# A transformer block on 32 sequences: the start of the kernel rewritten as a round of its own

**Profile.** One profiled execution on the slowest core, in us unless ns is written; L12 is line 12 of the kernel. 1 busy time (PEld: TensorE's weight loads), 2 busy tenths in 40 slices (PEclk: granted clock), 3 DMA queues, 4 the chain that ended last, 5 costly groups with the idle time before them and its releaser, 6 DMA issues.

```text
span 2105.1 us, 49457 instructions
## 1 busy us (share of the span) xinstructions
PE 1994.6 (95%) x16562; PEld 1413.4 (67%) x16562; DVE 1533.2 (73%) x5352; ACT 1379.7 (66%) x2753; POOL 1414.9 (67%) x2701
## 2 busy tenths in 40 slices
PE   2789999999999999999999999999999999999996
PEld 1447776777777677766777766667777666777765
DVE  6577777777777777777877777787777778777751
ACT  0257766677766667766667777666777766677762
POOL 3257766767766676776677777667777666777663
PEclk6699999999999999999999999999999999999997
DMA  4233333323333332333333333333233333323310
GB/s 101 71 88 100 113 106 92 92 81 97 101 113 102 91 91 86 88 110 111 91 93 95 89 90 113 106 92 92 84 95 100 113 98 93 91 88 89 100 43 29
DMA packets 190162, 195.77 MB, mean 93 GB/s; under 512 B 44058, under 2 KB 165018, under 8 KB 189850
## 3 DMA queue, kind: packets, MB, share of 16 engines
q1 hardware_dynamic: 183764, 175.81, 29.3%
q0 software_dynamic: 6144, 16.79, 2.7%
HBM read 37.85 MB, written 17.83 MB: 26 GB/s over the span
## 4 chain that ended last, share of the span: by engine, by line
PE 61%; POOL 13%; SPq 9%; issue 6%; DMA 4%; DVE 3%; ACT 2%; POOLq 0%; ACTq 0%; DVEq 0%
PE pv_bank L873 11%; PE st_bank L832 10%; PE acc_bank L961 9%; PE s_bank L855 9%; SPq L310 8%; PE ffn_bank L941 7%; PE front_bank L890 5%; PE front_bank L900 5%; POOL h_lo L440 4%; POOL parts L433 3%; POOL prob L427 3%; DMA q_aug<-m_parts 2%; POOL res L447 2%; PE front_bank L881 2%; PE acc_bank L914 1%
## 5 line engine op out<-in xcount | busy, mean ns | idle before, releaser
L611 DVE CUSTOM_DVE_ANT_0 s_bank<-s_bank,mask 128x512 f32<-128x512 f32 (+3 forms) x2048 | 961.5, 511 | 227.3 <-PE s_bank L855 223.1
L533 ACT ACTIVATE prob<-st_bank 128x512 f32<-128x512 f32 x1280 | 733.8, 598 | 223.8 <-PE st_bank L832 218.5
L427 POOL TENSOR_SCALAR_AFFINE_SELECT prob<-prob 128x256 f32<-128x256 f32 (+1 forms) x1280 | 457.9, 368 | 337.8 <-ACT prob L533 331.3
L832 PE MATMUL st_bank<-q_aug,k_aug 112*128 112x128 bf16 (+3 forms) x3584 | 508.2, 246 | 19.0 <-DMA q_aug<-m_parts 17.5
L855 PE MATMUL s_bank<-k_aug,q_aug 102*128 102x512 bf16 (+3 forms) x2048 | 491.9, 301 | 14.5 <-DVE row_max L611 9.6
L832 PEld LDWEIGHTS st_bank<-q_aug,k_aug 112*128 112x128 bf16 (+1 forms) x3584 | 231.7, 98 | 222.8 <-ACT prob L533 102.6
L440 POOL TENSOR_TENSOR h_lo<-h_full,h_hi 128x512 fp32r<-128x512 f32 x256 | 328.2, 1282 | 77.7 <-ACT h_hi L589 77.4
L873 PE MATMUL pv_bank<-prob,v_aug 128*32 128x512 f32 (+3 forms) x4096 | 356.1, 442 | 5.1 <-POOL prob L427 5.1
L941 PE MATMUL ffn_bank<-x2T_hi,w1T 128*128 128x256 f32 x1024 | 291.4, 317 | 2.4 <-ACT h_full L585 2.0
L611 DVE DVE_READ_ACCUMULATOR2_ANT row_max<- 128x1 f32 x2048 | 285.6, 139 | 0.7
L585 ACT ACTIVATE h_full<-ffn_bank,b_col 128x256 f32<-128x256 f32 x512 | 215.4, 474 | 94.1 <-PE ffn_bank L941 78.7
(11 more groups left out here) (113 smaller groups left out, 2853.5 us busy)
## 6 DMA issues: line engine op xcount, KB each, us to landing
q_aug<-parts SPq DMA_DIRECT2D x384, 128.0 KB, 2.4
k_aug<-parts SPq DMA_DIRECT2D x384, 128.0 KB, 2.7
res<-emb SPq DMA_DIRECT2D x32, 512.0 KB, 4.9
yT<-y_raw SPq DMA_DIRECT2D x128, 128.0 KB
inv_denom<-inv_scratch SPq DMA_DIRECT2D x64, 256.0 KB
out<-res SPq DMA_DIRECT2D x32, 512.0 KB, 2.9
emb<-table,ids POOLq DMA_INDIRECT x128, 3.0
q_aug<-m_parts SPq DMA_DIRECT2D x128, 12.0 KB
```

The source lines that it names most:

```text
L427: pool.affine_select(out=v, in_=v, compare_op=ALU.is_ge, fill=0.0, base=0, pattern=pat, channel_multiplier=-1).then_inc(zero_done, 1)
L533: act.activation(prob[:, m, :], st_bank[n % 2][:], ACT.Exp).then_inc(exp_done, 1)
L611: ins = dve.tensor_tensor_reduce(bank_cols, bank_cols, mask[:, T - w:T], 1.0, MASKED, ALU.add, ALU.max, row_max[:, g % 2, GH * h + qb:GH * ...
L832: ins = pe.matmul(st_bank[n % 2][:, col + a - q0:col + z - q0], k_aug[0:rows, par, GH * g + h, q0:q0 + P], q_aug[0:rows, par, GH * g + h, ...
```

**Old kernel.**

| | before |
|---|---|
| median of three runs | 2108.31 us |
| profiled execution, its own time | 2106.83 us |
| its span | 2105.1 us |
| TensorE busy, matmul | 1994.6 us (95%) |
| VectorE busy | 1533.2 us (73%) |
| ScalarE busy | 1379.7 us (66%) |
| GpSimd busy | 1414.9 us (67%) |
| embedding gather, one issue to landing, median | 3.0 us |

**Reference program.**

```python
h = table[x]                                    # (32, 512, 256)
q, k, v = split(layernorm(h) @ W_attn.T, 3)     # 16 heads of 16
s = q @ k.T / 4 + slope[head] * (key - query)   # causal
h = h + (softmax(s) @ v) @ W_proj.T

gamma = mean(abs(W))                            # for W1 (1024 x 256) and W2 (256 x 1024)
Wq = clip(round(W / (gamma + 1e-5)), -1, 1)
out = h + relu(layernorm(h) @ Wq1.T + b1) @ Wq2.T + b2
```

**Change tried.** The prologue and round -1 become one function `first_round` on each engine, in an order of its own, and the rounds start at t = 0.

- ScalarE issues the loads of the feed-forward and output weights, once the gather of batch 0 has landed; the constants of the second buffer are loaded in round 0.
- Transposes and projections of batch 0 use four banks instead of one, q and k come ahead of v, and a part of q or k is spread into the score operands as soon as it is made (before, after all three were made).
- VectorE sums the feed-forward weights between the remainders of q and k. It rounds them in slots 1, 4, 7 and 9 of round 0; TensorE transposes them in eight pieces (slots 6 to 19) and ScalarE copies these out.
- The raw feed-forward weights lie in the upper half of the second score buffers.

Cut to its core:

```diff
+W_Q, W_K, W_V, W_SUMMED, W_LEVELS = 6, 12, 14, 16, 19
+W_TERNARY = (23, 27)
+TERNARY_SLOT = {1: 0, 4: 1, 7: 2, 9: 3}
+W_CHUNK_SLOT = {6: 0, 8: 1, 10: 2, 12: 3, 13: 4, 15: 5, 17: 6, 19: 7}
+CONSTANTS_SLOT = 21
...
-        raw_w1 = prob[:, 4:8, :].rearrange("p a b -> p (a b)")
-        raw_w2 = res[:].rearrange("p a b c -> p (a b c)")
+        raw_w1 = q_aug[:, 1, H // 2:, :].rearrange("p h t -> p (h t)").bitcast(F32)
+        raw_w2 = k_aug[:, 1, H // 2:, :].rearrange("p h t -> p (h t)").bitcast(F32)
...
-        w_bank = [front_bank, ffn_bank, acc_bank, pv_bank]
+        attn_w_bank = [front_bank, ffn_bank, acc_bank]
+        proj_w_bank, level_bank = st_bank
+        first_xt_bank = [pv_bank, front_bank]
+        first_qk_bank = [ffn_bank, acc_bank, pv_bank, front_bank]
+        first_v_bank = [ffn_bank, acc_bank]
...
-            for t in range(-1, NB + 2):
+            for t in range(NB + 2):
                 iteration(t, t % 2)
...
         @block.sync
             def iteration(t, par):
                 for slot in range(SLOTS):
+                    if t == 0 and slot == CONSTANTS_SLOT:
+                        sp.wait_ge(w_ev, 1 + FFN_CHUNKS)
+                        score_constants(1)
...
+            def first_spread(n):
+                aug, given = (q_aug, Q_PARTS) if n % 2 == 0 else (k_aug, K_PARTS)
+                h0 = 8 * (n // 2)
+                for part, made in enumerate((qk_hi, qk_mid, qk_lo)):
+                    sp.wait_ge(made, n + 1)
+                    for k in range(TERMS):
+                        if given[k] == part:
+                            dst = aug[ALIBI_ROWS + k:ALIBI_ROWS + PART_ROWS:TERMS, 0, h0:h0 + 8, :]
+                            sp.dma_start(dst.rearrange("p h t -> p (h t)"), parts[:, n, part, :]).then_inc(aug_in[n], 16)
+            def first_round():
+                load_ids(0)
+                sp.dma_start(raw_attn, w_attn.rearrange("(j p) c -> p j c", p=P)).then_inc(attn_in, 16)
+                sp.wait_ge(emb_in, 64)
+                score_constants(0)
+                load_ids(1)
+                first_spread(0)
+                first_spread(1)
+                first_spread(2)
+                first_spread(3)
...
+                max_out(0, 0, 0)
...
         @block.scalar
-            act.wait_ge(bias_in, 32)
-            act.wait_ge(w_ready, 1)
+            def ffn_weights(n):
+                act.wait_ge(w_mm, n + 6)
+                dst = w1T[:, :, 256 * n:256 * n + 256] if n < 4 else w2T[:, 2 * n - 8:2 * n - 6, :]
+                act.copy(dst, ffn_bank[:].rearrange("p (c f) -> p c f", c=2)).then_inc(w_ev, 1)
+            def first_round():
+                act.wait_ge(emb_in, 64)
+                act.dma_start(raw_w1..., w1...).then_inc(ffn_w_in, 16)
+                act.dma_start(raw_w2..., w2...).then_inc(ffn_w_in, 16)
+                act.dma_start(raw_proj, w_proj...).then_inc(proj_in, 16)
+                for n in range(2):
+                    split_high(xT_hi[:, n, :], first_xt_bank[n][:], xt_mm, xt_hi, 2, 0, n)
+                for n in range(4):
+                    split_high(parts[:, n, 0, :], first_qk_bank[n][:], qk_mm, qk_hi, 4, 0, n)
+                    qk_middle(0, n)
+                act.wait_ge(w_mm, 4)
+                act.copy(wp[:], proj_w_bank[:].rearrange("p (c f) -> p c f", c=2)).then_inc(w_ev, 1)
+                for n in range(2):
+                    values(0, 0, n, first_v_bank[n])
+                max_rows(0, 0)
...
         @block.vector
+            def sum_weights(n):
+                dve.wait_ge(ffn_w_in, 32)
+                raw = (raw_w1, raw_w2)[n]
+                link(dve.tensor_reduce(w_sum[:, n:n + 1], raw, AX.X, ALU.add, apply_absolute_value=True))
+            def ternary(k):
+                n, half = divmod(k, 2)
+                w = (raw_w1, raw_w2)[n][:, FC * P * half:FC * P * half + FC * P]
+                link(dve.tensor_scalar(below, w, w_thr[:, 2 + n:3 + n], None, ALU.is_lt))
+                link(dve.scalar_tensor_tensor(out=w, in0=w, scalar=w_thr[:, n:n + 1], in1=below,
+                                              op0=ALU.is_gt, op1=ALU.subtract))
...
-                    max_unit(t, par, slot)
+                    max_unit(*score_unit(t, slot))
+                    if t == 0 and slot in TERNARY_SLOT:
+                        ternary(TERNARY_SLOT[slot])
...
+            def first_round():
+                dve.wait_ge(const_ok, 8)
+                attention_weights(0)
+                attention_weights(1)
+                dve.wait_ge(emb_in, 64)
+                for n in range(2):
+                    statistics(emb[:, 0], 0, (2 * n, 2 * n + 1), 0, 4 * n)
+                value_weights()
+                normalise(emb[:, 0], 0, range(NT), 0, ln1_done)
+                for n in range(2):
+                    x_low(0, n, first_xt_bank[n])
+                qk_remainder(0, 0, first_qk_bank[0])
+                dve.wait_ge(emb_in, 128)
+                for n in range(2):
+                    statistics(emb[:, 1], 0, (2 * n, 2 * n + 1), 1, 4 * n)
+                qk_remainder(0, 1, first_qk_bank[1])
+                sum_weights(0)
+                qk_remainder(0, 2, first_qk_bank[2])
+                sum_weights(1)
+                qk_remainder(0, 3, first_qk_bank[3])
+                levels()
+                for n in range(UNITS):
+                    max_unit(0, n)
+                normalise(emb[:, 1], 0, range(NT), 1, ln1_done)
+                for n in range(UNITS, LEAD):
+                    max_unit(0, n)
...
         @block.tensor
+            def ffn_weights(n):
+                pe.wait_ge(w_step, W_TERNARY[n // 4])
+                pe.wait_ge(w_ev, n + 1)
...
+                chunk(ffn_bank, pairs)
...
+            def first_round():
...
+                pe.wait_ge(w_step, W_Q)
+                for n in range(2):
+                    x_transpose(0, n, first_xt_bank[n])
+                pe.wait_ge(w_step, W_V)
+                for n in range(4):
+                    if n == 3:
+                        pe.wait_ge(xt_lo, 2)
+                    qk_project(0, n, first_qk_bank[n])
+                pe.wait_ge(proj_in, 16)
+                chunk(proj_w_bank, [raw_proj[:, i, P * c:P * c + P] for c in range(CC) for i in range(2)])
+                for n in range(2):
+                    pe.wait_ge(qk_r, n + 1)
+                    v_project(0, n, first_v_bank[n])
+                pe.wait_ge(w_step, W_SUMMED)
+                pe.matmul(level_bank[:, 0:2], ones, w_sum[:], start=True, stop=True).then_inc(w_mm, 1)
+                for n in range(UNITS + 2):
+                    s_unit(0, n)
+                pe.wait_ge(qk_r, 4)
+                max_transpose(0, 0)
+                for n in range(UNITS + 2, LEAD):
+                    s_unit(0, n)
+                pe.wait_ge(w_step, W_LEVELS)
...
             def iteration(t, par):
+                if t == 1:
+                    pe.wait_ge(w_ev, 1 + FFN_CHUNKS)
                 for slot in range(SLOTS):
+                    if t == 0 and slot in W_CHUNK_SLOT:
+                        ffn_weights(W_CHUNK_SLOT[slot])
```

More of the change, by code:

```diff
@@ L45 @@
 TERMS = 6
[L50 to L54, removed]
+W_Q, W_K, W_V, W_SUMMED, W_LEVELS = 6, 12, 14, 16, 19
+W_TERNARY = (23, 27)
+FFN_CHUNKS = FC
+TERNARY_SLOT = {1: 0, 4: 1, 7: 2, 9: 3}
+W_CHUNK_SLOT = {6: 0, 8: 1, 10: 2, 12: 3, 13: 4, 15: 5, 17: 6, 19: 7}
+CONSTANTS_SLOT = 21
 class Batch:
@@ L376, in _ @@
[L376 to L384, removed]
@@ L386, in _ @@
+            first_round()
             schedule(sp, iteration)
@@ L502, in iteration @@
                         hidden_low(t - 1, F1_SLOT[slot])
[L504 to L507, removed]
+            def first_round():
+                gather(0, 0, range(NT))
+                reciprocal_root(0, 0, 0)
+                gather(1, 1, range(NT))
+                qk_low(0, 0)
+                reciprocal_root(1, 0, 0)
+                for n in (1, 2, 3):
+                    qk_low(0, n)
+                max_split(0, 0)
+            first_round()
             schedule(pool, iteration)
@@ L533, in exp_unit, with qk_middle, values @@
                 act.activation(prob[:, m, :], st_bank[n % 2][:], ACT.Exp).then_inc(exp_done, 1)
+            def qk_middle(b, n):
+                act.wait_ge(qk_r, upto(b, 4, n + 1))
+                act.copy(parts[:, n, 1, :], qk_rest[:]).then_inc(qk_mid, 1)
+            def values(b, par, n, src):
+                act.wait_ge(v_mm, upto(b, 2, n + 1))
+                wait(act, pv_mm, 12, b - 2, 12)
+                dst = v_aug[:, par, 2 * n:2 * n + 2, :, :].rearrange("p k h (d o) -> p k h d o", o=2)
+                act.copy(dst[:, :, :, :, 0], src[:].rearrange("p (k h d) -> p k h d", k=2, h=H)).then_inc(v_ev, 1)
+            def ffn_weights(n):
[4 more added lines that the diff above has]
+                act.wait_ge(emb_in, 64)
+                act.dma_start(raw_w1.rearrange("p (j c) -> p j c", c=C),
```

(140 more changed lines are left out.)

67 lines of the change are left out of this document (24 added, 43 removed).

**After the run.** The kernel now needs 0.62% less time.

The changed kernel takes 2094.61 us (median of five runs, 2091.94 to 2098.39) beside 2108.83 us of the kernel before on the same chip: a ratio of 0.9938, 95% interval 0.9923 to 0.9954. It is faster by 14.2 us, where 27 us were forecast; the time lies above the forecast's range of 2072 to 2092.

A forecast was written before the change was run, and what follows sets the result against it. Only round 0's beginning and length were taken to count: the first exponential about 36 us earlier (gather 9, chain about 20, banks and order some 7), less 9 us in round 0, gives 27 us: 2081 us, between 2072 and 2092.

The forecast's parts named there:

- the forecast's 55: Start of round 0: the first exponential, at 91.0 us before, was to come near 55 us.
- a wait that the forecast named: Round 0: the second buffer's constants, loaded only after the last copy, may hold up batch 1's first scores; no separate size.
- The gather lands near 14 us, 9 us saved: Start of the kernel: batch 0's gather, landing at 23.5 us behind weight loads, lands near 14 us, saving 9.
- Summing, rounding and copying the feed-forward weights leave the chain, 20 us saved: VectorE, 25.6 to 46.5 us, ahead of the first transpose: this work leaves the chain, saving about 20 us.
- four banks and the new order save 7 more: Batch 0, 46.5 to 75.9 us: four banks, q and k first, parts spread as made, save some 7 us.
- the forecast's 36 us: Start of the kernel: all savings up to the first exponential together, about 36 us.
- Round 0 grows by 9 us: Round 0: roundings of 8.2 us on VectorE, some 4 absorbed, plus pieces and constants, cost 9 us in all.
- The steady rounds are untouched: Rounds after round 0: nothing changes, so only round 0's beginning and length count.
- The rival that the forecast gave for a slower kernel: Start gains only the gather's 9 us, roundings and pieces take about 15 in round 0: 2114 us; slower 0.03.

**Why the prediction was right in direction and nearly twice too large.**

The change made the kernel 14.2 us faster (2108.83 to 2094.61 us), not 27. The main cause of the gain is the one that was named: batch 0 no longer waits for the feed-forward weights to be rounded and transposed, which took VectorE 14.2 us ahead of batch 0's first transpose, and its embedding gather lands 10.3 us sooner. The first exponential came 28.4 us earlier. This is read from the two traces; no run put either wait back alone.

The shortfall of 12.8 us has three parts. The first exponential came at 62.6 us, 7.6 later than the forecast's 55; round 0 grew by 11.5 us instead of 9; and 2.7 us of the 16.9 gained by round 1 don't show in the medians. The main cause is in the first part: the token ids of batch 1, loaded late, held up engines that work in order, and with the ids loaded early, and nothing else changed, the first exponential came at 57.2 us, 5.4 sooner. The score constants of the second buffer, a wait that the forecast named, cost round 0 4.5 us. With both moved ahead, round 1 began 25.6 us before its old place in one trace and 21.2 in another, against 16.9 in the change and 27 in the forecast, and the whole kernel's ratio to the kernel before fell from 0.9938 to 0.9871 in one series and 0.9864 in the other.

- *The gather lands near 14 us, 9 us saved.* Right: its last issue took 2.70 us to land, at 13.2 us instead of 23.5.
- *Summing, rounding and copying the feed-forward weights leave the chain, 20 us saved, and four banks and the new order save 7 more; first exponential near 55 us.* Here the main step failed, in two terms. It put at nothing VectorE's wait for all of batch 1's gather, which stands between the first and the second remainder of batch 0 (what the high part of q or k leaves for its other parts), with GpSimd's gather of batch 1 ahead of the low parts of batch 0. That gather waited 16.6 us for 2 KB of ids, behind four loads of constants on the same queue, and VectorE stood for 13.9 us. The first exponential came at 62.6 us. With the ids in a tile of their own and loaded early, it came at 57.2 us; with the ids merely issued ahead of the constants, at 58.0 us. And the 20 us were too many: the two sums, 2.2 us each, stayed on the chain, between the remainders of q and k, and the normalisation of batch 0, which lies in the same stretch, had to run as before. Only the roundings and copies left it, 14.2 us, from 32.3 to 46.5 us. With early ids the start gained 33.8 of the forecast's 36 us. The gather's 10.3 and these 14.2 make 24.5; the other 9.3 are what four banks, the new order and the waits that are left come to together, and no run took them apart. So it is partly luck that the sum lies only 2.2 us off once the ids are early: a term that was too large stands beside others that were too small. Behind the ids stood the next waits, VectorE's 5.7 us for the gather and TensorE's 8.2 us for the output weights; whether the start reaches 55 us without them was not tried. In one of two traces with both loads moved ahead, the output weights landed 28.2 us after their issue instead of 23.7, and the whole gain at the start was gone again.
- *Round 0 grows by 9 us: some 4 of the roundings' 8.2 us, and what the pieces and the constants hold up.* Right in kind, a little small: it grew by 11.5 us, from 57.2 to 68.7, or by 10.2 if it is counted to the first exponential of round 1. With the roundings left out it took 63.0 us, with half of the constants loaded early 64.2 us. So the roundings cost 5.7 us and the constants 4.5; the remaining 1.3 us, if the two add, are the eight pieces and the rest. Of the roundings' 8.2 us, 2.5 were absorbed, where some 4 were forecast; counted to the first exponential of round 1 it is 4.0, as forecast. The constants' load after the last copy, a danger that the forecast named, is one: TensorE waited 5.3 us for a transfer of 10 us.
- *The steady rounds are untouched, so the gain at round 1 is the gain of the whole.* Not shown to the last microseconds: round 1 began 16.9 us earlier, and the medians differ by 14.2. The two traced executions, from which the 16.9 is read, differ by 12.4 us, so in them 4.5 us were lost after round 1 had begun. In both kernels a round takes mostly about 61.4 or about 62.7 us, and which ones are long differs between kernels and executions. In the round that ended at 318.7 us the changed kernel lost 1.5 us on the kernel before, and there the queue's issue of six parts of k took 4.9 us, where the same six take 3.8 in most rounds. What makes an issue long was not found. With one trace of the kernel before, and single executions of one kernel up to 8 us apart, it stays open whether the loss belongs to the change or to scatter.

The rival that the forecast gave for a slower kernel, roundings and pieces one after another in round 0 at 15 us and a start that gains 9, is refuted: the start gained three times that.

**What to carry to other kernels.**

When work is moved off a critical path, read each engine's new order line by line: the work behind a wait for something unrelated (here the next batch's gather in front of this batch's remainders) inherits that wait. A small load that others wait for goes ahead of the slow ones on its queue; and constants that have to wait for a buffer can be split, so that the half that is free goes early. When two moved loads each cost a few microseconds, expect a third behind them: undo them one at a time and together, and look at more than one execution.

**What the runs showed of the hardware.**

The loads of constants, 6 to 10 rows of 16 KB each, were slow for their size: in round 0 of the changed kernel four of them, 464 KB issued within 1.3 us, were done 9.99 us after the start of the last issue. In the packets of that trace each row is one packet, 29 in all, with a median of 2.2 us. The parts of q and k, 128 KB each from all 128 partitions, land in a median of 2.4 us (into q's operand) and 2.8 us (into k's) on the same queue, six issued one behind the other. The two kinds also differ in where they read from and in the size of their packets, and none of this was varied alone. The 2 KB of ids behind four loads of constants, with the weights running beside them, took 18.4 us; issued ahead of the four, they had served GpSimd after 4.1 us.

```profile
q_aug<-parts SPq DMA_DIRECT2D x384, 128.0 KB, 2.4
k_aug<-parts SPq DMA_DIRECT2D x384, 128.0 KB, 2.8
```

These lines are of section 6 of the page after (out<-in, engine, count, KB each, median us to landing). The Trainium skill's page "DMA: Bandwidth & Descriptors", section "Why a DMA increments its semaphore by 16 and not by 1", says that a load goes to as many engines as the largest number up to 16 that divides the sizes of its slowest dimension on both sides; an estimate by that page gives the constants with 6, 7 and 10 rows 6, 7 and 10 engines, and the parts 16. The order of the times above agrees with it, but no run here counted a load's engines.

TensorE's granted clock fell in the wait for the constants, which ended at 107.2 us: it was 1.00 of full speed, the level of 2.4 GHz, in the stretch from 95.0 to 106.6 us, in which TensorE was busy for 5.24 us, and 0.50, the level of 1.2 GHz, in the next 6.8. With half of the constants loaded early, and the wait gone, it stayed at 1.00 from 80 to 120 us, with TensorE busy for 32.73 of the 40. Two rows of the change, one of that run:

```profile
95.00:106.60 11.60, 5.24 (x47) 2.62 (x44) 4.67 (x18) 5.37 (x11) 5.66 (x13) 1.00 0.79 101
106.60:113.40 6.80, 6.18 (x28) 2.40 (x29) 3.74 (x9) 2.15 (x5) 2.19 (x4) 0.50 0.56 132
```

```profile
80.00:120.00 40.00, 32.73 (x276) 18.33 (x273) 29.88 (x107) 26.15 (x51) 22.41 (x49) 1.00 0.48 127
```
